# Two staging buffers for the theta and phi tables, and their sines issued inside the first chunk

**Profiler page.** The page is one execution under the profiler, slowest core; times in us unless marked ns, Lnnn a source line. Parts: engine busy times, 40 slices in busy tenths (PEclk is TensorE's granted clock), DMA queues, the critical chain, the costliest instruction groups (busy, mean ns, idle before and its releaser), DMA issues.

```text
span 1514.0 us, 14767 instructions; the slowest of 8 cores (1507.4 to 1514.0 us)
## 1 busy us (share of the span) xinstructions
PE 742.0 (49%) x5125; PEld 406.0 (27%) x5125; DVE 755.4 (50%) x1409; ACT 335.3 (22%) x828; POOL 225.3 (15%) x127
## 2 busy tenths in 40 slices
PE   0000135646464646465564646464646556464654
PEld 0000123323232323232322323242323232232321
DVE  0000154666565655656566656565565656665541
ACT  0111120313222130404031312213040403131222
POOL 1011000111112030302111111203030211111113
PEclk9999965969697877879696969787787969696977
DMA  9555300010010101010101001010101010100001
GB/s 166 112 131 119 82 1 29 3 38 21 0 58 0 58 0 58 1 56 2 56 3 36 22 0 58 1 58 0 58 1 57 2 56 3 42 17 1 30 1 56
DMA packets 18123, 56.51 MB, mean 37 GB/s; under 512 B 1217, under 2 KB 5249, under 8 KB 18050
## 3 DMA queue, kind: packets, MB, share of 16 engines
q0 software_dynamic: 8000, 20.97, 6.9%
q1 hardware_dynamic: 10050, 34.59, 6.8%
HBM read 41.98 MB, written 16.78 MB: 39 GB/s over the span
## 4 chain that ended last, share of the span: by engine, by line
PE 37%; DVE 29%; ACT 11%; DMA 10%; issue 6%; DVEq 5%; ACTq 1%; POOL 1%; POOLq 0%
PE pb L121 10%; PE pb L468 8%; ACT e_bf L301 7%; PE pb L352 6%; DVE pT_sb L618 5%; DVE negm L589 4%; PE pb L363 4%; DMA stage<-th 4%; PE pb L375 3%; DVEq L633 3%; DVE m2t L634 3%; DVE xnT_sb L541 3%; DVE attT_bf L656 2%; DMA stage<-thn 2%; DMA stage<-phn 2%
## 5 line engine op out<-in xcount | busy, mean ns | idle before, releaser
L241 POOL TENSOR_TENSOR stage<-fscr 128x1024 f32<-128x1024 bf16 x32 | 62.2, 1944 | 1091.5 <-ACT fscr L136 858.7
L121 PE MATMUL pb<-sin_r,xnT_sb 128*128 128x512 bf16 x512 | 139.2, 434 | 100.7 <-ACT fscr L136 100.7
L301 ACT ACTIVATE e_bf<-pb,negms 128x256 bf16<-128x256 f32 x256 | 117.4, 485 | 171.2 <-DVE negms L594 171.2
L528 DVE TENSOR_SCALAR xn_bf<-x_sb,rstd,negmr 128x1024 bf16<-128x1024 f32 x32 | 67.4, 2146 | 167.3 <-ACTq L283 167.3
L468 PE MATMUL pb<-wo_r,attT_bf 128*128 128x512 bf16 x256 | 113.6, 623 | 71.5 <-DVE attT_bf L656 71.5
L121 PE MATMUL pb<-cos_r,xnT_sb 128*128 128x512 bf16 x512 | 144.1, 445 | 0.0
L618 DVE CAST pT_sb<-pb 128x512 bf16<-128x512 f32 x128 | 79.5, 683 | 109.8 <-PE pb L410 109.8
L289 ACT ACTIVATE scr<-scr 128x1024 f32<-128x1024 f32 x16 | 16.9, 1057 | 486.3 <-DVE scr L549 486.3
L352 PE MATMUL pb<-xnT_sb,wq_b 128*128 128x256 bf16 x512 | 85.7, 348 | 62.3 <-DVE xnT_sb L541 62.3
L341 PE MATMUL pb<-ident_sb,xn_bf 128*128 128x128 bf16 x256 | 19.1, 231 | 175.1 <-DVE xn_bf L528 175.1
L136 ACT ACTIVATE fscr<-pb 128x512 bf16<-128x512 f32 x128 | 73.1, 596 | 142.4 <-PE pb L121 129.9
(11 more groups left out here) (85 smaller groups left out, 1118.4 us busy)
## 6 DMA issues: line engine op xcount, KB each, us to landing
x_sb<-x SPq DMA_DIRECT2D x16, 1024.0 KB, 6.8
y<-out_sb SPq DMA_DIRECT2D x16, 1024.0 KB, 6.9
stage<-th POOLq DMA_DIRECT2D x4, 1024.0 KB, 5.3
stage<-thn POOLq DMA_DIRECT2D x4, 1024.0 KB, 9.1
stage<-ph POOLq DMA_DIRECT2D x4, 1024.0 KB, 5.2
stage<-phn POOLq DMA_DIRECT2D x4, 1024.0 KB, 8.6
wq_b<-wq POOLq DMA_DIRECT2D x1, 1024.0 KB, 17.1
wk_b<-wk POOLq DMA_DIRECT2D x1, 1024.0 KB, 23.8
```

What stands on the lines that cost most here:

```text
L121: li = t_.matmul(pb[6 + half][:, :], xnT_sb[:, ppf + 256 * dt + 128 * u: ppf + 256 * dt + 128 * u + 128], w_s[:, 1024 * dt + 512 * half: 1 ...
L241: g.tensor_mul(stage[:, 0:1024], fscr[:, 0:1024], fscr[:, 0:1024])
L301: sc.activation(e1_bf[:, 2048 * u + 256 * h: 2048 * u + 256 * h + 256], sl, AF.Exp, bias=negms[:, c:c + 1], scale=0.125, accum_out=den[:, ...
L528: v.tensor_scalar(xn_bf[:, 1024 * u:1024 * (u + 1)], x_sb[:, pq + 1024 * u:pq + 1024 * (u + 1)], rstd[:, u:u + 1], negmr[:, u:u + 1], ALU. ...
```

**Starting point.**

| what | before |
|---|---|
| time, median of 2 runs | 1518.27 us (1517.8 to 1518.74) |
| the profiled execution's own time | 1515.59 us |
| its span, slowest core | 1514.0 us (cores 1507.4 to 1514.0) |
| busy PE / DVE / ACT / POOL | 742.0 / 755.4 / 335.3 / 225.3 us |
| mean granted TensorE clock | 0.808 to 0.812 of full speed |
| DMA share of 16 engines, 0 to 50 / 50 to 100 / 100 to 150 / 150 to 200 us | 0.90 / 0.50 / 0.55 / 0.30 |
| TensorE busy in the same stretches | 0.67 / 0.00 / 0.00 / 14.91 us |
| granted clock, 200 to 290 us, then 90 us stretches to 560 us | 0.68, 0.79, 0.79, 0.78 |
| theta or phi piece, issue to landing, median | 5.3 / 5.2 us |
| noise piece (added in place), issue to landing, median | 9.1 (theta) / 8.6 us (phi) |

**Computes.**

```python
xn = _layernorm(x, axis=-1)
x = x + attn(xn) + ffn(xn)

# attn: 16 chunks of 256 tokens, 8 heads of 64, in sequence
sq = elu(q_s) + 1.0; sk = elu(k_s) + 1.0
att_mem = sq @ mem / (sq @ z)
mem = mem + einsum('bhlk,bhlv->bhkv', sk, v_s); z = z + sum(sk)
att = gate * att_mem + (1 - gate) * softmax(q_s @ k_s.T * scale) @ v_s
out = att @ Wo

# ffn
real = xn @ cos(theta + theta_noise)
imag = xn @ sin(phi + phi_noise)
return sqrt(real * real + imag * imag)
```

**Change tried.** A second buffer `stageB` is added. Pieces go to `stage` and `stageB` in turn, with a semaphore per buffer for the first transfer and one for the accumulating transfer. GpSimd now starts the first transfer of piece n ahead of the accumulating transfer of piece n - 1, and the first transfer of piece n waits only for the sine of piece n - 2. On ScalarE the 8 sines leave their place ahead of `ln_chain(0)`: three follow it, and the other five are put between the activations of chunk 0. No arithmetic changes.

```diff
--- before.py
+++ after.py
@@ -45,6 +45,7 @@
     cos_r = sbt("cos_r", [128, 8192], BF16)
     sin_r = sbt("sin_r", [128, 8192], BF16)
     stage = sbt("stage", [128, 2048], F32)
+    stageB = sbt("stageB", [128, 2048], F32)
     x_sb = sbt("x_sb", [128, 4096], F32)
     out_sb = sbt("out_sb", [128, 4096], F32)
     xn_bf = sbt("xn_bf", [128, 2048], BF16)
@@ -89,7 +90,8 @@
     pb = [pst(f"pb{i}", [128, 512]) for i in range(8)]
 
     s_x = [sem("s_x0"), sem("s_x1")]; s_o = [sem("s_o0"), sem("s_o1")]; s_mcp = sem("s_mcp")
-    s_wg = sem("s_wg"); s_tl = sem("s_tl"); s_bld = sem("s_bld")
+    s_wg = sem("s_wg"); s_bld = sem("s_bld")
+    s_tb = [sem("s_tb0"), sem("s_tb1")]; s_ta = [sem("s_ta0"), sem("s_ta1")]
     s_ia = sem("s_ia"); s_iv = sem("s_iv"); s_ip = sem("s_ip"); s_ig = sem("s_ig")
     s_ln = sem("s_ln"); s_xa = sem("s_xa"); s_lnc = sem("s_lnc")
     s_xnt = sem("s_xnt"); s_xne = sem("s_xne")
@@ -218,19 +220,29 @@
                                                  k=w_d.shape[0] // 128),
                             w_d[:, :].rearrange("(k p) m -> p k m",
                                                 p=128)).then_inc(s_wg, 16)
-            for i, (a_d, n_d) in enumerate(((th_d, thn_d), (ph_d, phn_d))):
+            srcs = []
+            for a_d, n_d in ((th_d, thn_d), (ph_d, phn_d)):
                 for p in range(NTH):
-                    if i * NTH + p > 0:
-                        g.wait_ge(s_ia, 2 + i * NTH + p)
-                    src = a_d[256 * p:256 * (p + 1), :].rearrange(
-                        "(gg pp) d -> pp gg d", pp=128)
-                    srcn = n_d[256 * p:256 * (p + 1), :].rearrange(
-                        "(gg pp) d -> pp gg d", pp=128)
-                    stg3 = stage[:, :].rearrange("p (gg d) -> p gg d", gg=2)
-                    g.dma_start(stg3, src).then_inc(s_tl, 16)
-                    g.wait_ge(s_tl, 32 * (i * NTH + p) + 16)
-                    g.dma_start(stg3, srcn,
-                                accum_op=ALU.add).then_inc(s_tl, 16)
+                    srcs.append((
+                        a_d[256 * p:256 * (p + 1), :].rearrange(
+                            "(gg pp) d -> pp gg d", pp=128),
+                        n_d[256 * p:256 * (p + 1), :].rearrange(
+                            "(gg pp) d -> pp gg d", pp=128)))
+            stg3 = [stage[:, :].rearrange("p (gg d) -> p gg d", gg=2),
+                    stageB[:, :].rearrange("p (gg d) -> p gg d", gg=2)]
+
+            def emit_accum(m):
+                g.wait_ge(s_tb[m % 2], 16 * (m // 2 + 1))
+                g.dma_start(stg3[m % 2], srcs[m][1],
+                            accum_op=ALU.add).then_inc(s_ta[m % 2], 16)
+
+            for n in range(2 * NTH):
+                if n >= 2:
+                    g.wait_ge(s_ia, n + 1)
+                g.dma_start(stg3[n % 2], srcs[n][0]).then_inc(s_tb[n % 2], 16)
+                if n >= 1:
+                    emit_accum(n - 1)
+            emit_accum(2 * NTH - 1)
             for t in range(nch):
                 for u in range(2):
                     if t == 0 and u == 0:
@@ -253,18 +265,22 @@
             sc.wait_ge(s_bld, 32)
             sc.activation(grow_bf[:, :], brow[:, :], AF.Sigmoid).then_inc(s_ia, 1)
             sc.drain().then_inc(s_ia, 1)
-            for i in range(2):
+
+            def emit_sin(n):
+                i, p = divmod(n, NTH)
                 dst = cos_r if i == 0 else sin_r
-                for p in range(NTH):
-                    sc.wait_ge(s_tl, 32 * (i * NTH + p + 1))
-                    if i == 0:
-                        sc.wait_ge(s_ig, 1)
-                        sc.activation(dst[:, 2048 * p:2048 * (p + 1)],
-                                      stage[:, :], AF.Sin,
-                                      bias=cbias[:, 0:1]).then_inc(s_ia, 1)
-                    else:
-                        sc.activation(dst[:, 2048 * p:2048 * (p + 1)],
-                                      stage[:, :], AF.Sin).then_inc(s_ia, 1)
+                buf = stage if n % 2 == 0 else stageB
+                sc.wait_ge(s_ta[n % 2], 16 * (n // 2 + 1))
+                if n == 0:
+                    sc.wait_ge(s_ig, 1)
+                if i == 0:
+                    sc.activation(dst[:, 2048 * p:2048 * (p + 1)],
+                                  buf[:, :], AF.Sin,
+                                  bias=cbias[:, 0:1]).then_inc(s_ia, 1)
+                else:
+                    sc.activation(dst[:, 2048 * p:2048 * (p + 1)],
+                                  buf[:, :], AF.Sin).then_inc(s_ia, 1)
+
             smv3 = smv[:, :].rearrange("p (u c) -> p u c", c=2)
 
             def ln_chain(tt):
@@ -283,14 +299,20 @@
                 sc.drain().then_inc(s_lnc, 1)
 
             ln_chain(0)
+            for n in range(3):
+                emit_sin(n)
             for t in range(nch):
                 pp = 2048 * (t % 2)
                 sc.wait_ge(s_mq, t + 1)
                 sc.activation(scr[:, 1024:2048], scr[:, 0:1024],
                               AF.Exp).then_inc(s_eq, 1)
+                if t == 0:
+                    emit_sin(3)
                 sc.wait_ge(s_mk, t + 1)
                 sc.activation(scr[:, 3072:4096], scr[:, 2048:3072],
                               AF.Exp).then_inc(s_ek, 1)
+                if t == 0:
+                    emit_sin(4)
                 for u in range(2):
                     sc.wait_ge(s_mx, 2 * t + u + 1)
                     for h in range(8):
@@ -303,6 +325,8 @@
                                       sl, AF.Exp, bias=negms[:, c:c + 1],
                                       scale=0.125, accum_out=den[:, c:c + 1])
                     sc.drain().then_inc(s_e1, 1)
+                    if t == 0:
+                        emit_sin(5) if u == 0 else (emit_sin(6), emit_sin(7))
                     if t >= 1:
                         ffn_evac(sc, t - 1, u)
                         if u == 1:
```

**Estimate beforehand.** The prediction took the serial table loading ahead of chunk 0 as the bound: chunk 1 starting near 171 instead of 254 us saves 83 us, 1518 - 83 = 1435 us, range 1422 to 1450.

**After the run.** New time over old: 0.9424, so faster.

| what | before | after |
|---|---|---|
| time, median | 1518.66 us (8 runs) | 1431.67 us (9 runs, 1430.44 to 1435.98) |
| ratio, 95% interval | | 0.9424 (0.9406 to 0.9441) |
| span of the profiled execution, slowest core | 1514.0 us (core 7) | 1434.4 us (core 3) |
| mean of the 8 cores' spans | 1511.2 us | 1425.5 us |
| first transposes of chunk 1, 8 cores | 249.8 to 255.1, mean 252.4 us | 166.0 to 173.0, mean 169.5 us |

The kernel became 5.8% faster. The last two rows split the 85.7 us that the mean core gained: 82.9 us lie before chunk 1 starts, 2.8 us behind it.

What follows compares the result with a forecast made beforehand.

Steps and rivals of the forecast that it cites:

- chunk 0 (the first 256 tokens) is computed while the tables load: At start-up, chunk 0 hides behind the table loads; claimed as the larger part of the 83 us saved.
- a period of 14 us from sine to sine: In the table-loading loop, sine, 0.5 us issue gap and pair of transfers make 14 us a piece, against about 17.
- an estimate of 11.5 us for the pair: In the loading loop, a pair of transfers with fixed latencies overlapped takes 11.5 us, at most 14.7 us as today.
- The sum up to the start of chunk 1: From first accumulation through sines and chunk 0's exponentials (142 us), chunk 1 starts near 171 instead of 254 us.
- The last two sines: Sines of the last two table pieces on ScalarE, claimed done by 162 us, before chunk 1 starts near 171.
- the sixth sine as what the exponentials of chunk 0's second half wait for: In chunk 0, the sixth sine ends at 133 us, then layer-norm chain and second half's exponentials end at 142.
- the steady part: The steady chunks don't touch the changed code, so the gain is only how much earlier chunk 1 begins.
- The slower case: Queue contention and chunk 0's ScalarE waits push chunk 1 beyond 254 us: over 28 us a piece, about 1550 us; slower 0.01.

**Why the prediction was right.**

The forecast was 1435 us (1422 to 1450); the measured time is 1431.67 us against 1518.66 before.

**The main cause is that chunk 0 (the first 256 tokens) is computed while the tables load.** Before, ScalarE's in-order stream had all 8 sines ahead of the first layer-norm chain; the last sine started only at 171 to 175 us, and chunk 1 at 252.4 us on the mean core. With the sines moved and nothing else, the kernel took 1446.27 us: 72 of the 87 us, with the loading no faster (17.5 us a piece). With the two buffers alone and the sines in their old place it took 1492.58 us, 26 us saved. The two overlap by 11 us (16 us at the start of chunk 1): with the sines in their old place chunk 0 waits for all eight pieces, and the second buffer brought the eighth sine 26.7 us earlier; with the sines moved its last wait is the sixth, which came only 10.8 us earlier.

**That two buffers give a period of 14 us from sine to sine, and not half of the 17 us before, was right.** The forecast rested on each sine gating the next plain transfer (theta or phi), with the accumulating transfer (the noise, added in place) queued behind it, and on an estimate of 11.5 us for the pair. The trace after has 0.72 + 10.85 = 11.6 us for the pair and sines 14.2 us apart, 15.6 us where ScalarE's table is loaded again. When the noise transfer was issued ahead of the wait for the sine, the period fell to 12.3 us and the kernel to 1409.86 us: it was the order of the stream, not a busy queue, that held the sine in the loop. The Trainium skill, ScalarE: Activation LUTs, What ACT_TABLE_LOAD costs, gives about 1283 ns for a table load, and this trace agrees with 1.28 us; the same section adds a drain of about 1380 ns to each switch, and that doesn't show here: the sine that starts at 112.98 us ends at 114.89, and the next table load starts at 114.91.

**The sum up to the start of chunk 1 was right to 2 us on the mean core.** Predicted: 171 instead of 254 us, 83 us saved; measured on the mean core 169.5 instead of 252.4, 82.9 us. The terms fit as well: the fifth sine was forecast to end at 118 and the sixth at 133 us, and on the mean core they ended at 118.0 and 133.6 us. Some luck is in it: the sum was built on rows of one core, core 7, which was among the late ones before (254.3 us) and among the early ones after (166.1 us), 88 us earlier. The slowest core of the profiled execution, which sets its time, started chunk 1 at 173.0 us, 2 us behind the forecast. The last two sines were forecast to end at 162 us and ended at 150 to 156 us; nothing waited for them.

**What was too coarse: the sixth sine as what the exponentials of chunk 0's second half wait for.** It ends last before them, but by little. Issued behind them instead, it gave chunk 1 only 4.2 us on average (the second half's exponentials started 14.6 and not 17.2 us after the first half's). The fifth sine bounds the chunk almost as closely.

**What was left out: the steady part.** The forecast held the time from the start of chunk 1 to the end constant; it became 2.8 us shorter (1258.8 to 1256.0 us), about the 3.3 us by which the forecast was high. It appears in each kernel that has the second buffer and its loop (1255.7 to 1256.4 us) and not with the moved sines alone (1259.5 us). VectorE's `xn_bf` group is shorter by as much on every core: 67.4 us before and with the moved sines alone, 64.4 us after and in each other kernel with the second buffer. This is told below; no run changed it by itself, so that it is the whole of the 2.8 us isn't shown.

The slower case, in which waits inside chunk 0 would push chunk 1 past 254 us, needed over 28 us a piece; the longest distance of two sines on any core was 16.3 us.

**What to carry to other kernels.**

An engine's stream is in order: a long set-up loop at its head holds back all the work behind it, even work that needs none of its results. Place each set-up step just ahead of its first user, or between steps of the first tile, and look there before adding buffers; here that was worth 72 us, and the second buffer 15 us more. With two buffers, check also in which order the issuing engine waits: a transfer issued behind a wait that it doesn't need stays in the loop, which cost this kernel 22 us.

**What was not expected of the hardware.**

**Some instructions of VectorE and GpSimd hold each other up, and who comes first matters.** Timelines of core 7 as chunk 1 prepares the input of chunk 2, before and then after:

```profile
306.68 1.89 POOL L241 TENSOR_TENSOR stage<-fscr 128x1024 f32<-128x1024 bf16 x1 [11.88 <-ACT magb L149]
306.83 4.60 DVE L528 TENSOR_SCALAR xn_bf<-x_sb,rstd,negmr 128x1024 bf16<-128x1024 f32 x2
```

```profile
217.92 3.10 DVE L552 TENSOR_SCALAR xn_bf<-x_sb,rstd,negmr 128x1024 bf16<-128x1024 f32 x2
218.12 2.35 POOL L253 TENSOR_TENSOR stage<-fscr 128x1024 f32<-128x1024 bf16 x1 [13.85 <-ACT magb L151]
```

Before, GpSimd started 0.15 us ahead and the pair of VectorE instructions took 4.60 us; after, it started 0.20 us later, the pair took 3.10 us and GpSimd's instruction 2.35 instead of 1.89 us. Alone, such a VectorE instruction takes 0.80 us (the shortest of its group). This happened in chunks 1 and 9 of core 7, 2 x 1.5 = 3.0 us, all that the group lost. In chunk 9 the effect on the whole chunk can be read: from its transposes to those of chunk 10 it took 78.9 to 80.0 us on the 8 cores, against about 82 us on each core before; on some cores the next chunks gave part of it back. The Trainium skill, SBUF — State Buffer, SBUF: two separate sides, describes a port pair shared by GpSimd and VectorE that, for certain VectorE instructions, the engine that comes first holds for its whole instruction while the other waits; these rows agree with it, 0.80 us alone against 2.30 us. GpSimd started 0.5 us after ScalarE's `magb` had ended and not 0.2 us as in the other chunks; why was not tried and stays open.

**The granted clock of chunk 0.** Stretches of core 7 before, then after; columns: stretch, its length, busy us (count) of PE, PEld, DVE, ACT and POOL, granted clock, DMA share, GB/s.

```profile
175.00:200.00 25.00, 14.91 (x104) 10.95 (x104) 10.38 (x16) 5.19 (x8) 0.00 (x0) 1.00 0.00 1
225.00:254.00 29.00, 13.68 (x117) 7.68 (x118) 15.38 (x39) 0.09 (x1) 0.00 (x0) 0.56 0.00 1
```

```profile
0.00:50.00 50.00, 13.39 (x97) 10.12 (x98) 11.14 (x20) 4.38 (x8) 7.35 (x18) 1.00 0.98 188
75.00:100.00 25.00, 0.00 (x0) 0.00 (x0) 3.62 (x5) 8.04 (x6) 1.95 (x2) 0.50 0.60 130
137.00:166.00 29.00, 13.45 (x120) 7.22 (x120) 15.15 (x39) 5.29 (x5) 1.21 (x1) 0.58 0.36 71
```

In both kernels nearly all projections of chunk 0 ran at a granted clock of 1.00, and the clock then fell towards 0.50, the lower level of 1.2 GHz. Before, core 7 had 1.00 up to 200 us, most of it with TensorE idle, and then 0.57 up to 254 us; after, it had 1.00 up to 50 us only and 0.50 to 0.61 up to 166 us. From there to the end both have 0.79, which is why the mean went from 0.81 to 0.78 although the kernel is faster. It cost nothing here: the way from the second half's exponentials to chunk 1 has 0.56 before and 0.58 after, and took 29.2 and 28.9 us.
